# A preparation of distances done batch by batch, with an approximate inverse root and its correction partly on GpSimd

**Profiler page.** The page is one execution under the profiler, slowest core; times in us unless marked ns, Lnnn a source line. Parts: engine busy times, 40 slices in busy tenths (PEclk is TensorE's granted clock), DMA queues, the critical chain, the costliest instruction groups (busy, mean ns, idle before and its releaser), DMA issues. The chain is left out here.

```text
span 844.1 us, 10745 instructions
## 1 busy us (share of the span) xinstructions
PE 676.9 (80%) x3430; PEld 460.3 (55%) x3430; DVE 648.3 (77%) x2496; ACT 349.5 (41%) x527; POOL 127.8 (15%) x100
## 2 busy tenths in 40 slices
PE   1895678888888911845799987999899999999893
PEld 1333222222222200435656554999899999999893
DVE  8448599979999988959677761677887887878871
ACT  0436655342222212610311000556666666666650
POOL 5000500000000000001000000133344433333321
PEclk9998977897888855968899999999999999999997
DMA  8000400041000006040340001456666655566411
GB/s 346 4 1 0 156 24 27 0 147 33 27 25 0 0 0 249 1 182 1 104 151 26 25 13 55 186 188 220 223 227 212 197 189 182 182 195 226 133 20 19
DMA packets 28872, 88.56 MB, mean 105 GB/s; under 512 B 5392, under 2 KB 17936, under 8 KB 21776
## 3 DMA queue, kind: packets, MB, share of 16 engines
q1 hardware_dynamic: 22384, 77.06, 24.6%
q0 software_dynamic: 6144, 8.65, 5.4%
q10 hardware_dynamic: 288, 2.16, 0.7%
HBM read 73.92 MB, written 13.94 MB: 104 GB/s over the span
## 5 line engine op out<-in xcount | busy, mean ns | idle before, releaser
L1298 PE MATMUL ups<-xgT,wt 128*128 128x256 f32 x768 | 115.0, 286 | 16.6 <-DVE hidden_full L1383 15.2
L1298 PE MATMUL gps<-xgT,wt 128*128 128x256 f32 x768 | 113.0, 283 | 0.0
L1298 PEld LDWEIGHTS ups<-xgT,wt 128*128 128x128 f32 x768 | 101.3, 191 | 20.2 <-DVE hidden_full L1383 18.2
L1298 PEld LDWEIGHTS gps<-xgT,wt 128*128 128x128 f32 x768 | 101.3, 191 | 0.0
L1345 ACT ACTIVATE silE<-gps,bT 128x256 f32<-128x256 f32 x128 | 60.8, 475 | 89.8 <-PE gps L1298 89.5
L1305 PE MATMUL ops<-wt,hidE 128*128 128x256 f32 x768 | 97.9, 284 | 0.0
L1305 PEld LDWEIGHTS ops<-wt,hidE 128*128 128x128 f32 x768 | 93.7, 190 | 0.0
L411 DVE TENSOR_TENSOR_SCAN rows<-upper,entry_ring,dist 128x33 f32<-128x33 f32 x286 | 79.4, 278 | 17.7 <-DMA dist<-distances 13.2
L1383 DVE SCALAR_TENSOR_TENSOR hidden_full<-ups,bT,silE 128x256 f32<-128x256 f32 x128 | 61.8, 483 | 40.1 <-ACT silE L1345 40.0
L1271 POOL DMA_INDIRECT out_x<-so,ids x32 | 61.6, 1925 | 200.8 <-DVE so L1401 195.9
L531 PE MATMUL pair<-rows,minus_one 128*128 128x512 f32 (+1 forms) x72 | 71.8, 1087 | 0.0
(11 more groups left out here) (297 smaller groups left out, 1082.6 us busy)
## 6 DMA issues: line engine op xcount, KB each, us to landing
wn<-w_experts SPq DMA_DIRECT2D x27, 1024.0 KB, 7.0
raw<-w_experts SPq DMA_DIRECT2D x21, 1024.0 KB, 7.0
dist<-distances SPq DMA_DIRECT2D x17, 264.0 KB
X<-x SPq DMA_DIRECT2D x4, 512.0 KB, 5.9
C_early<-in_C SPq DMA_DIRECT2D x1, 2048.0 KB, 12.6
CT<-in_CT SPq DMA_DIRECT2D x1, 2048.0 KB, 16.9
C<-in_C SPq DMA_DIRECT2D x1, 2048.0 KB, 13.6
spanD<-spans SPq DMA_DIRECT2D x1, 2048.0 KB, 7.2
```

The source lines that it names most:

```text
L1298: last = nc.tensor.matmul(ps[ft % 2][:, :], wt[k][:, w, at:at + P], xgT[k][:, x, kc * CAP:(kc + 1) * CAP], start=(kc == 0 and i == 0), sto ...
```

**Old kernel.**

| | us |
|---|---|
| median of 3 runs (range) | 847.75 (845.45 to 847.98) |
| profiled execution, its own time | 845.93 |
| its span | 844.1 |
| first transpose of normalized `x` on TensorE | 18.60 |
| matmuls of two neighbouring cases of tile 0 begin | 40.10, 43.07 |
| last correction of tile 0 ends on VectorE | 77.24 |
| second function begins its work (GpSimd memset) | 85.38 |
| first and last scan of the recurrence begin | 93.50, 286.6 |
| VectorE waits for loads of distances in the recurrence | 5.3 (once) |
| VectorE and TensorE busy in the 53.5 us from 93.5 | 50.6, 40.3 |

**Reference program.**

```python
def _pairwise_euclidean(a, b):
    aa = jnp.sum(a * a, axis=-1)[:, None]
    bb = jnp.sum(b * b, axis=-1)[None, :]
    return jnp.sqrt(jnp.maximum(aa + bb - 2.0 * a @ b.T, 0.0))
# D = _pairwise_euclidean(ctx, layernorm(x))
# R[i, j] = D[i, j] + min(R[i-1, j], R[i, j-1], R[i-1, j-1]), then backtrack from the end
# x = x + tanh(g) * aligned;  x = x + tanh(g) * experts(layernorm(x))
```

**Patch.** In `prepare_distances` inputs come batch by batch. Inverse roots of the variances and of the squared distances come from one ScalarE function, `Abs_reciprocal_sqrt`, with one correction step. ScalarE normalizes and evacuates; the row of squared norms is added by four matmuls against the identity. Only 32 rows of tile 0 are laid and stored there; the other 96 are laid in `accumulate_costs`. All cases of tile 1 are formed there too (before, four of them were formed earlier), and GpSimd corrects them. Transposes into the layout are ordinary matmuls. Some constants are made later.

```diff
 def distance_matmuls(...):
-        nc.tensor.matmul(bank(bd)[:, :], h["ones_row"][0:1, :], h["bbrow"][0:1, b, :], start=False, stop=True).then_inc(done, 1)
+        for t in range(ST):
+            last = nc.tensor.matmul(bank(bd)[:, t * P:(t + 1) * P], h["bb"][:, b * ST + t:b * ST + t + 1].to_broadcast([P, P]), h["ident"][:, :],
+                                    start=False, stop=(t == ST - 1))
+        last.then_inc(done, 1)
 def distance_transposes(...):
-        for i in range(4):
-            last = nc.tensor.transpose(bank[g % 4][:, i * P:(i + 1) * P], rv[:, :, 4 * g + i], h["ident"][:, :])
+        for i in range(size):
+            last = nc.tensor.matmul(bank[g % len(bank)][:, i * n:(i + 1) * n], rv[:, :, size * g + i], h["ident"][:, part], start=True, stop=True)
+def refine_slowly(nc, h, step, bd, y, done):
+    r, d = h["root"][:, bd, :], h["d2"][:, bd, :]
+    if step == 0:
+        ins = nc.gpsimd.tensor_tensor(out=r, in0=d, in1=y, op=ALU.mult)
+    elif step == 1:
+        ins = nc.gpsimd.tensor_tensor(out=y, in0=r, in1=y, op=ALU.mult)
+    elif step == 2:
+        ins = nc.gpsimd.tensor_scalar(out=y, in0=y, scalar1=-0.5, scalar2=1.5, op0=ALU.mult, op1=ALU.add)
+    else:
+        ins = nc.gpsimd.tensor_tensor(out=r, in0=r, in1=y, op=ALU.mult)
 # prepare_distances, ScalarE
+            for b in range(B):
+                inverse(b)
+                normalize(b)
+                squares(0, range(SIDES * b, SIDES * (b + 1)))
+                turn(b)
+                if b:
+                    inverses(b - 1)
 # prepare_distances, VectorE
+            def roots(b):
+                for step in range(3):
+                    for bd in range(SIDES * b, SIDES * (b + 1)):
...
+                        refine(nc.vector, h, step, bd, y[:, bd, :], newton)
+            statistics(0)
+            statistics(1)
+            for b in range(2, B):
+                roots(b - 2)
+                statistics(b)
...
+            roots(B - 2)
+            roots(B - 1)
 # prepare_distances, TensorE
+            turn(0)
+            for b in range(1, B):
+                turn(b)
+                distances(b - 1)
+            distances(B - 1)
+            pe.wait_ge(newton, 3 * BD)
+            distance_transposes(nc, pe, h, bank[6:8], 16, slice(0, SOON), w_T, lambda g: None)
-            distance_matmuls(nc, pe, h, 1, lambda bd: bank[4 + bd], next_done, lambda bd: pe.wait_ge(d_evac, 4 + bd + 1), range(4))
 # prepare_distances, SyncE
-            sp.dma_start(dd[:, PAD + SOON:PAD + P, :], laid[:, SOON:P, :]).then_inc(h["laid_out"][1], 16)
 # accumulate_costs, GpSimd
+            for i in range(2):
+                for step in range(4):
+                    for bd in range(4 * i, 4 * i + 4):
...
+                        refine_slowly(nc, h, step, bd, y[:, bd % 4, :], newton)
 # accumulate_costs, VectorE
-                for i in range(2):
-                    if 0 <= t - SUBTRACT[i] < 4:
-                        correct(i, t - SUBTRACT[i])
-                    if 0 <= t - SCALE[i] < 8:
-                        correct(i, 4 + t - SCALE[i])
 # accumulate_costs, TensorE
-            distance_matmuls(nc, pe, h, 1, lambda bd: bank[bd], d_done, lambda bd: pe.wait_ge(d_evac, bd - 3), range(4, BD))
+            distance_transposes(nc, pe, h, bank[0:4], 4, REST, rest_T, lambda g: pe.wait_ge(rest_ev, g - 3) if g >= 4 else None)
+            distances(range(4))
+            pe.wait_ge(rest_ev, NTG)
             for q in range(PIECES):
                 compare(q)
                 if q:
                     left_at(q - 1)
                 lean(q)
+                if q == 0:
+                    distances(range(4, BD))
                 if q in LAY:
-                    pe.wait_ge(newton, BD)
+                    pe.wait_ge(newton, 4 * BD)
 # accumulate_costs, ScalarE
+            def rest():
+                act.wait_ge(laid_out[0], 16)
+                for g in range(NTG):
+                    act.wait_ge(rest_T, g + 1)
+                    dst, src = distance_group(h, bank[0:4], g, REST)
+                    nc.scalar.activation(dst, src, ACT.Copy).then_inc(rest_ev, 1)
+                act.wait_ge(rest_ev, NTG)
+                act.dma_start(dd[:, PAD + SOON:PAD + P, :], laid[:, SOON:P, :]).then_inc(laid_out[1], 16)
```

More of the change, by code:

```diff
@@ L72, in distance_transposes @@
+        last.then_inc(done, 1)
+def distance_transposes(nc, pe, h, bank, size, part, done, free, groups=None):
     rv = h["root"].rearrange("p i (k w) -> p (i k) w", w=W)
-    for g in groups:
+    n = part.stop - part.start
+    for g in range(W // size) if groups is None else groups:
         free(g)
-        for i in range(4):
-            last = nc.tensor.transpose(bank[g % 4][:, i * P:(i + 1) * P], rv[:, :, 4 * g + i], h["ident"][:, :])
+        for i in range(size):
+            last = nc.tensor.matmul(bank[g % len(bank)][:, i * n:(i + 1) * n], rv[:, :, size * g + i], h["ident"][:, part], start=True, stop=True)
@@ L77, in distance_transposes, with distance_group, refine @@
         last.then_inc(done, 1)
-def distance_group(h, bank, g):
-    return h["laid"][:, :, 1 + 4 * g:5 + 4 * g].rearrange("p i w -> p w i"), bank[g % 4][:, :].rearrange("p (w i) -> p w i", w=4)
+def distance_group(h, bank, g, part=slice(0, P)):
+    n = part.stop - part.start
+    return h["laid"][:, part, 1 + 4 * g:5 + 4 * g].rearrange("p i w -> p w i"), bank[g % len(bank)][:, 0:4 * n].rearrange("p (w i) -> p w i", w=4)
 def mirrored(ap, bd):
     return ap[:, ::-1] if bd % SIDES else ap
+def refine(engine, h, step, bd, y, done):
+    r, d = h["root"][:, bd, :], h["d2"][:, bd, :]
+    if step == 0:
+        ins = engine.tensor_tensor(out=r, in0=d, in1=y, op=ALU.mult)
+    elif step == 1:
+        ins = engine.scalar_tensor_tensor(out=y, in0=r, scalar=-0.5, in1=y, op0=ALU.mult, op1=ALU.mult)
+    else:
+        ins = engine.scalar_tensor_tensor(out=r, in0=y, scalar=1.5, in1=r, op0=ALU.add, op1=ALU.mult)
+    ins.then_inc(done, 1)
@@ L130, in prepare_distances @@
         dd = h["dd"]
+        soon = lambda g: (laid[:, 0:SOON, 1 + 16 * g:17 + 16 * g].rearrange("p i w -> p w i"), bank[6 + g][:, :].rearrange("p (w i) -> p w i", w=16))
         @block.sync
@@ L182, in _ @@
         def _(act):
[L183 to L188, removed]
-                    i = bd * (ST // SIDES) + n
[L190 to L199, removed]
-            for i in range(2):
[L201 to L209, removed]
+            def inverse(b):
+                tiles = slice(b * ST, (b + 1) * ST)
+                act.wait_ge(var_ready, b + 1)
+                nc.scalar.activation(sd[:, 1, tiles], sd[:, 0, tiles], ACT.Abs_reciprocal_sqrt).then_inc(inverse_ready, 1)
+            def normalize(b):
+                act.wait_ge(scale_ready, b + 1)
+                for t in range(b * ST, (b + 1) * ST):
+                    nc.scalar.activation(XN[:, t, :], X[:, t, :], ACT.Identity, scale=sd[:, 3, t:t + 1], bias=sd[:, 4, t:t + 1]).then_inc(xn_ready, 1)
@@ new lines, in squares, with turn @@
+            def squares(n, cases):
+                for bd in cases:
+                    i = bd * (ST // SIDES) + n
+                    act.wait_ge(c_in[B if n else bd // SIDES], 16)
+                    if n or bd:
+                        act.wait_ge(aa_ready, n * BD + bd)
+                    nc.scalar.activation(junk[:, :], early[:, n, bd, :], ACT.Square, accum_out=aa[:, i:i + 1]).then_inc(aa_ready, 1)
+            def turn(b):
+                for g in range(KC * b, KC * (b + 1)):
+                    act.wait_ge(x_T, g + 1)
+                    nc.scalar.activation(XT[:, g % KC, b, :], bank[4 + g % KC][:, :], ACT.Copy, scale=-2.0).then_inc(x_Te, 1)
@@ new lines, in inverses @@
+            def inverses(b):
+                for bd in range(SIDES * b, SIDES * (b + 1)):
+                    i = bd * (ST // SIDES)
+                    act.wait_ge(aa_ready, bd + 1)
+                    act.wait_ge(d_done, bd + 1)
+                    nc.scalar.activation(d2[:, bd, :], mirrored(bank[bd % 4], bd), ACT.Relu, bias=aa[:, i:i + 1]).then_inc(d_evac, 1)
+                for bd in range(SIDES * b, SIDES * (b + 1)):
+                    act.wait_ge(d_evac, bd + 1)
+                    nc.scalar.activation(y[:, bd, :], d2[:, bd, :], ACT.Abs_reciprocal_sqrt, bias=h["tiny"][:, :]).then_inc(y_ready, 1)
@@ new lines, in _ @@
+            act.wait_ge(tiny_ready, 1)
+            for b in range(B):
[5 more added lines that the diff above has]
+                    inverses(b - 1)
+            squares(1, range(BD // 2))
+            inverses(B - 1)
+            squares(1, range(BD // 2, BD))
+            act.wait_ge(w_T, 1)
+            dst, src = soon(0)
+            nc.scalar.activation(dst, src, ACT.Copy).then_inc(w_evA, 1)
@@ L218, in link, with statistics @@
                 dve.wait_ge(vch, n[0])
[L220 to L223, removed]
+            def statistics(b):
+                tiles = slice(b * ST, (b + 1) * ST)
+                dve.wait_ge(x_in[b], 16)
```

(164 more changed lines are left out.)

129 lines of the change are left out of this document (36 added, 93 removed).

**Estimate beforehand.** A serial chain over three engines bounds the kernel until the first tile is stored, then VectorE and TensorE nearly level. 847.75 - 7 (preparation) + 19 (recurrence) + 1 (GpSimd) = about 861 us, range 847 to 877.

**Effect.** New time over old: 1.0327, so slower.

The changed kernel took 874.89 us (median of 4 runs, 872.43 to 877.0) beside 847.54 us before: a ratio of 1.0327, with a 95% interval of 1.0299 to 1.0355. It is slower by 27 us. The forecast was 861 us with a range of 847 to 877.

A forecast was written before the change was run, and what follows sets the result against it.

The forecast's parts named there:

- 32 transposes by ordinary matmuls to 78: Preparation, first layout: after corrections end at 70 us, 32 transposes as ordinary matmuls end at 78, laying at 79.
- the 96 late rows: Recurrence, TensorE: transposing the 96 late rows there adds 8 to 11 us.
- laying tile 1: Recurrence, TensorE: laying as ordinary matmuls adds 4 to 6 us more.
- About 4 us sooner: Preparation: the first layout is laid at 79 us, given as about 4 us sooner than the earlier 84.0.
- the 16 us from the distances of one batch to those of the next: Preparation, batches not fully overlapped: 6 us distances, some 5 squared distances, inverses and correction, 5 statistics, normalization and turning.
- Another 3 us from the small first store: End of preparation: the small first store, without the large one beside it, brings the first row another 3 us forward.
- The recurrence 19 us later, 1 for GpSimd: Recurrence: TensorE's 24 to 29 us of added work, partly absorbed, costs 19 us against its start; GpSimd adds 1.
- step 98 and the layout of tile 1: Recurrence: VectorE cannot pass step 98 before five pieces are marked, nor step 128 before the second tile is laid.
- GpSimd 50 to 65 us, ending about when the layout wants them: Recurrence: GpSimd's 32 correction operations of 512 columns may take 50 to 65 us, ending about when the layout needs them.
- Partly under the same stall: Recurrence: GpSimd holding up VectorE's two-input work would cost several us more, partly hidden under the stall for TensorE.
- the strongest way to the other side: Whole kernel: batches overlap better, TensorE's added work fits its gaps, layout in time; 14 us gained, 838 us; faster 0.15.

**Why the prediction was wrong in size.**

The forecast was 861 us, 13 us slower; the measured time is 874.9, 27 us slower. The direction and the bound were read rightly, and the time lies inside the range. The loss was twice as large as the likeliest case. The first row of the recurrence was to begin 7 us earlier and began 3.7 later: 10.7 of the 14 us that are missing. Another 2.3 came before row 128 and 2.3 behind it, which the forecast had at nothing and no run explains (the profiled pair differs by 28.3 us, 1 more than the medians).

The main cause of the outcome: the transposes into the layout had been made with the transpose operation (one instruction for a 128x128 block), and the change makes them as ordinary fp32 matmuls, two instructions of 0.22 us each on a stationary operand with every 32nd column. With the transpose operation put back and GpSimd's work kept, the kernel took 855.1 us instead of 874.9. This is 20 of the 27 us. The other part is GpSimd: with its corrections also left out it took 844.6 us, and with them on VectorE 844.5, 1 to 3 us under the kernel before.

- **"32 transposes by ordinary matmuls to 78"**, that is 8 us in the preparation, from corrections that end at 70. This is the step that failed. The prediction put the 32 blocks at 8 us as ordinary matmuls (as transposes they took 5.6 in the kernel before); they took 14.1. The same mis-sized price stands in two more terms: 14.2 us for the 96 late rows, laid in the recurrence (8 to 11 forecast), and 10.2 us more for laying tile 1 (4 to 6 forecast). All layouts take 42.4 us of TensorE; with the transpose operation they take 13.4.
- **"About 4 us sooner" with the first layout.** It was to be ready at 79, which against 84.0 is 5 us sooner and not 4, and it was ready at 90.0, 6.0 later than before. Of these 11 us, 6 are the transposes. The other 5 are a second step that failed, the 16 us from the distances of one batch to those of the next. The batches ran one after the other, as foreseen, but the matmuls of their distances began 18 and 19 us apart (20.86, 38.99, 58.28). The stage that was put too low is statistics, normalization and turning: 5 us forecast, 7.0 measured both times (31.95 to 38.99 and 51.25 to 58.28). Squared distances, inverses and correction took the 5 us forecast. The matmuls of the second batch took 7.2 us instead of 6; the granted clock over 38.9 to 46.3 us was 0.75, after 10.33 us of idle and the turning. The corrections ended at 74.7, 70 was forecast. That is still 2.5 us earlier than before the change.
- **Another 3 us from the small first store.** Nearly so: from layout to first row 9.5 us became 7.2.
- **The recurrence 19 us later, 1 for GpSimd.** From the first row to row 128 it took 93.1 us and takes 115.4: 22.3 us more. The sum of 20 was near, but in part by luck: TensorE's added work came to 36 us (about 12, 14.2 and 10.2) instead of 24 to 29, and 14 of them did not lengthen the recurrence, where the forecast had let 5 to 10 disappear. That both steps named for it, step 98 and the layout of tile 1, would bind was right: VectorE waited 13.85 us for the distances of row 128.
- **GpSimd 50 to 65 us, ending about when the layout wants them.** It took 34.2 us: 1.27 us for two inputs, 0.62 for one, of 512 columns. The forecast had scaled the 0.53 us of a one-input operation with its 128 columns, and at four times as many it hardly grew. The work ended at 165.4, 13 us before the layout began. Its price is not its length. It held up VectorE's two-input work by 26 us. "Partly under the same stall" was too careful: the whole of it lay there, and leaving it out alone gave 875.7 us, no gain. It cost 10.5 us only once TensorE's transposes were quick again (855.1 to 844.6).
- **Where the expected gain of the change went.** Without the two costs the moved work does fit: with the transpose operation and the corrections on VectorE, row 128 begins at 183.1 us, 3.5 us earlier than before, though four more cases and the late rows are in the recurrence. It is not free: from the first row to row 128 that kernel takes 95.8 us, 2.7 more than before, and of the 6.1 us by which its first row is earlier (87.35 against 93.50) only 1 to 3 are left in the total. Of the strongest way to the other side (TensorE's added work fits into its gaps, 838 us) this half was nearly sound. Its other half was not: the first row was never 14 us earlier. Nor does its sum come out, as 847.75 less 14 is 834.

The Trainium skill, "TensorE: Matmul & The Clock Gate", section "Terms", calls the transpose mode four times faster for fp32. Here the trace agrees in direction: in tile 1 a block took 0.44 us as a matmul and 0.12 by the transpose operation, 3.6 times; from neighbouring columns the matmul took 0.23, which is 1.9 times the transpose on strided ones.

**What to carry to other kernels.**

A transpose written as a matmul against the identity looks like the same instruction in a diff, and is not: in fp32 look for the count and the spacing in the trace before giving up the transpose operation to gain a column selection, above all when the stationary operand is strided. Work given to GpSimd beside a chain of short two-input VectorE instructions cost that chain one GpSimd instruction for each of its own; the same arithmetic as 24 VectorE instructions between the steps was free here, because VectorE had waits to fill. And where two engines are level, undoing one of two costs can show nothing (875.7 against 874.9 us) and the same edit 10.5 us after the other is undone, so try both together before acquitting either.

**What the hardware showed that I had not expected.**

- Two-pass fp32 matmuls that read every 32nd column follow at 0.22 us at a granted clock of 1.00 and at 0.50 alike; from neighbouring columns at 0.117 and 0.216. The transpose operation on the strided columns follows at 0.12 at 1.00. Why a second pass makes the stride matter was not found.
- The granted clock of TensorE rose under transposes and not under these matmuls. In the kernel before, after 7.47 us of idle, the 32 transposes of the first layout ran at 0.50 from 77.3 to 80.3 us, at 0.66 to 81.3 and at 1.00 to their end at 82.9. In the changed kernel the matmuls in their place, after 5.19 us of idle, ran at 0.50 for all of their 14.1 us, and the 14.2 us of the late rows as well.
- GpSimd's instructions and VectorE's two-input ones went one for one through both stretches, so a VectorE minimum of 0.19 us became 1.16 and its scan of 0.28 us 1.23.
- A copy of VectorE was stretched beside memsets of GpSimd: in the changed kernel `laid<-wall`, 0.39 us before, took 3.77 us while two memsets of 1.85 and 1.88 us ran. It lay ahead of the first statistics. That the memsets are the reason is not shown by a run of its own.
